# Relation rows gathered in other stages of a four-layer graph kernel, and an unread product ahead of TensorE's waits in two convolutions

**Profile.** How to read it: one execution, slowest core, us unless ns; L and a number is a source line. 1 busy time by engine, 2 the same in 40 slices (tenths; PEclk the granted TensorE clock), 3 DMA queues, 4 the chain that set the end, 5 groups by cost and what they waited for, 6 DMA issues and landing times. The chain is left out here.

```text
span 12901.6 us, 183420 instructions
## 1 busy us (share of the span) xinstructions
PE 8490.7 (66%) x60583; PEld 5914.4 (46%) x60583; DVE 4737.4 (37%) x7788; ACT 1508.0 (12%) x3044; POOL 7677.2 (60%) x7146
## 2 busy tenths in 40 slices
PE   5266500199956987896697995455445457777777
PEld 4144300044433543454353664445445456666666
DVE  6399700355551221222223223333333333333333
ACT  0067500000020010001001000000000011111112
POOL 3479866455316534643742443777777717777775
PEclk9965555599978988998896997666666658888889
DMA  9434411366636855775674874222222334443342
GB/s 210 160 157 193 172 42 43 81 191 188 177 108 176 234 170 180 211 230 177 182 228 131 241 229 148 52 52 52 53 52 53 50 57 120 120 119 119 118 118 89
DMA packets 1431775, 1769.17 MB, mean 137 GB/s; under 512 B 785415, under 2 KB 920577, under 8 KB 1427944
## 3 DMA queue, kind: packets, MB, share of 16 engines
q1 hardware_dynamic: 975761, 1361.55, 35.4%
q0 software_dynamic: 235216, 339.01, 10.5%
q10 hardware_dynamic: 220352, 61.87, 2.0%
HBM read 1374.27 MB, written 417.34 MB: 139 GB/s over the span
## 5 line engine op out<-in xcount | busy, mean ns | idle before, releaser
L881 PE MATMUL ps<-tx 125*64 125x512 fp8e4 x36000 | 3989.0, 384 | 481.0 <-DVE acc L829 297.3
L881 PEld LDWEIGHTS ps<-tx 125*64 125x64 bf16 x36000 | 2299.5, 111 | 2156.1 <-issue 640.0
L1121 POOL DMA_INDIRECT record<-tx,more x1664 | 1649.7, 991 | 1491.3 <-DVEq L1105 787.0
L1868 POOL DMA_INDIRECT tx<-table,tx x1792 | 1755.0, 979 | 613.3 <-issue 544.6
L2123 POOL DMA_INDIRECT tx<-u_table,idx_slot x1664 | 1674.0, 1006 | 682.8 <-issue 500.1
L556 POOL DMA_INDIRECT work<-in_L_gnn_rel_embed,tx x800 | 1555.1, 1944 | 533.6 <-DMA related<-work 262.5
L1883 PE MATMUL ps<-tx 128*64 128x100 f32 x3584 | 913.8, 355 | 1264.9 <-DMA tx<-table,tx 1264.9
L1883 PEld LDWEIGHTS ps<-tx 128*64 128x64 f32 x3584 | 643.6, 214 | 1307.9 <-issue 1307.9
L2177 PEld LDWEIGHTS ps<-tx 128*128 128x128 f32 x3328 | 862.5, 332 | 226.4 <-issue 193.1
L1909 DVE TENSOR_TENSOR acc<-acc,ps 64x100 f32 x1792 | 447.7, 250 | 1378.8 <-DVE acc L1909 1331.6
L1884 PE MATMUL ps<-tx 128*64 128x100 f32 x3584 | 890.2, 347 | 0.0
(11 more groups left out here) (274 smaller groups left out, 9239.7 us busy)
## 6 DMA issues: line engine op xcount, KB each, us to landing
tx<-pairs SPq DMA_DIRECT2D x1200, 640.0 KB
tx<-in_dst SPq DMA_DIRECT2D x207, 512.0 KB, 3.7
pairs<-acc SPq DMA_DIRECT2D x13, 6400.0 KB, 16.8
pairs<-tx SPq DMA_DIRECT2D x12, 6400.0 KB, 16.8
record<-x SPq DMA_DIRECT2D x16, 3808.0 KB
tx<-record SPq DMA_DIRECT2D x224, 272.0 KB, 3.0
tx<-related ACTq DMA_DIRECT2D x208, 256.0 KB, 6.2
tx<-pairs SPq DMA_DIRECT2D x100, 320.0 KB
```

The lines of the kernel that those rows point to most:

```text
L881: ins = nc.tensor.matmul(k.ps[64 * h:64 * h + 64, o, :], parts[:, part, at, :], k.pieces[slot][0:M, h, b, :], start=at + part == 0, stop=a ...
L1121: nc.gpsimd.indirect_dma_start(k.record[:, :], bass.IndirectOffsetOnAxis(k.q_index[:, s, u:u + 1], 0), k.q_record[:, s, u, :], None).then_ ...
L1868: nc.gpsimd.indirect_dma_start(k.b_rows[:, s, u, :], None, k.table[0:k.n, :], bass.IndirectOffsetOnAxis(k.b_index[:, s, u:u + 1], 0)).then ...
```

**Old kernel.**

- time, median of 3 (lowest to highest): 12912.63 us (12910.31 to 12931.46)
- profiled execution, its own time; its span: 12903.36 us; 12901.6 us
- TensorE busy (matmul): 8490.7 us, 66%
- GpSimd busy: 7677.2 us, 60%
- VectorE busy: 4737.4 us, 37%
- ScalarE busy: 1508.0 us, 12%
- mean DMA rate over the span: 139 GB/s

**Reference program.**

```python
# x: 12500 x 64; 212500 edges sorted by dst (200000 random ones and a self-loop for each node)
h = relu(layernorm(x)); x = x + L0(h)   # out = h + sum over edges of relu(h[src] / sqrt(deg src * deg dst)) * w
h = relu(layernorm(x)); x = x + L1(h)   # four GCN convolutions over the same graph, 64-128-64-128-64 wide
h = relu(layernorm(x)); x = x + L2(h)   # below
h = relu(layernorm(x)); x = x + L3(h)   # messages by an MLP on (h[src], h[dst], edge_attr), summed; an MLP on the sums

def L2(h):                              # rel_embed: 500 x 64, edge_type: 212500
    msg = (h[src'] + rel_embed[edge_type]) * edge_weight[:, None]
    return segment_sum(msg, dst', 12500)   # here dst' = src and src' = dst of the edge list, so not sorted
```

**Patch.** The 208 groups of relation rows are gathered elsewhere: 20 instead of 28 while the sources are counted, none instead of 72 while the adjacency is built, 92 instead of 60 in dense pass 0, and 32 instead of 16 in each of passes 1 to 3, there behind the scatters instead of ahead of them. From pass 0 on ScalarE issues the stores to `related`, which GpSimd issued before. Ten of the 16 transfers that fill the records with zeros (3.8 MB each) leave the preparation of the chunks and become 40 smaller ones, issued by ScalarE in pass 0 between its stores. In `convolve_wide`, which runs twice (first and third convolution), a bf16 product of 512 columns into a PSUM bank that nothing reads stands ahead of each of TensorE's three waits of a step.

```diff
-RELATED = (28, 72, 60, 16, 16, 16)
+RELATED = (20, 0, 92, 32, 32, 32)
+FILLED_EARLY = 6
+FILLS = 40
...
@@ prepare_chunks
-        @block.sync
-        def _(sp):
-            for j in range(6, 16):
-                sp.dma_start(k.record_fill[j, :, :, :], k.zero_rows.unsqueeze(1).to_broadcast([P, 14, 8 * REC])).then_inc(k.late_loaded, 16)
@@ build_adjacency
-        @block.gpsimd
-        def _(pool):
-            gather_relations_written_out(nc, k, pool, 1)
@@ gather_relations (before: fetch and store both on pool, fetch of one slot, then store of the other)
+    def fetch_all(pool):
+        with pool.Fori(0, count // 2) as i:
+            for s in range(2):
+                pool.wait_ge(kept[s], 16 * i + 1)
+                pool.sem_inc(k.paced, 1)
+                nc.gpsimd.tensor_copy(k.related_at[:, s, :], types[:, bass.ds((2 * i + s) * U, U)]).then_inc(copied, 1)
+                pool.wait_ge(copied, made + 2 * i + s + 1)
+                pool.sem_inc(k.paced, 1)
+                for u in range(U):
+                    nc.gpsimd.indirect_dma_start(ring[:, s, u, :], None, k.rel_embed, bass.IndirectOffsetOnAxis(k.related_at[:, s, u:u + 1], 0)).then_inc(fetched[s], 16)
+
+    def keep_all(act, beside=None):
+        def keep(i):
+            for s in range(2):
+                act.wait_ge(fetched[s], 16 * U * (first // 2 + i + 1))
+                act.sem_inc(k.paced, 1)
+                act.dma_start(k.related[bass.ds(first + 2 * i + s, 1), :, :].rearrange("a p c -> (a p) c"), ring[:, s, :, :].rearrange("p u f -> p (u f)")).then_inc(kept[s], 16)
...
+        with act.Fori(0, FILLS if beside else count // 2) as i:
+            keep(i)
+            if beside:
+                beside(i)
...
@@ sum_dense
                 ranks.load(act)
+                act.wait_ge(ranks.col_made, 5)
+                relations.keep_all(act, ranks.fill)
                 ranks.store(act)
             if places:
                 places.load(act)
                 places.fill_all(act)
+                if relations:
+                    relations.keep_all(act)
...
                 pool.wait_ge(ranks.loaded, 32)
-                gather_relations(nc, k, pool, 2, k.r_types, k.related_ring[1])
+                relations.fetch_all(pool)
             if places:
                 places.scatter_all(pool)
+                if relations:
+                    relations.fetch_all(pool)
@@ rank_records
+    def fill(i):
+        nc.scalar.dma_start(k.record_rest[bass.ds(i, 1), :, :, :].rearrange("a p t c -> (a p) t c"), k.r_fill.unsqueeze(1).to_broadcast([P, 4, 7 * REC])).then_inc(filled, 16)
@@ place_records, scatter_all
-        if side + 2 < len(RELATED):
-            gather_relations(nc, k, pool, side + 2, k.q_types, k.related_ring[2])
@@ convolve_wide
+def keep_busy(nc, k):
+
+    still, moving = k.ident[:, :].bitcast(BF16)[:, 0:64], k.ident[:, :].bitcast(BF16).unsqueeze(1).to_broadcast([P, 2, 2 * P])
+    nc.tensor.matmul(k.ps[0:64, 7, :].rearrange("p (a c) -> p a c", a=2), still, moving, start=True, stop=True, skip_group_check=True)
...
             def to_hidden(q, i, o):
+                keep_busy(nc, k)
                 pe.wait_ge(scaled, q + 1)
...
             def to_out(q, i, o):
+                keep_busy(nc, k)
                 pe.wait_ge(kept if residual else relued, q + 3)
...
             def turn(q, i, o):
+                keep_busy(nc, k)
                 pe.wait_ge(t_ready, q + 5)
```

More of the change, by code:

```diff
@@ L148, in load_and_index @@
                  for pad, of in zip(k.edge_pad, (a.src, a.dst, a.edge_type_500))]
-        k.late_loads = len(late) + 16
+        k.late_loads = len(late) + FILLED_EARLY
         k.late = late
@@ L326, in _ @@
                 sp.dma_start(to, of).then_inc(k.late_loaded, 16)
-            for j in range(6):
+            for j in range(FILLED_EARLY):
                 sp.dma_start(k.record_fill[j, :, :, :], k.zero_rows.unsqueeze(1).to_broadcast([P, 14, 8 * REC])).then_inc(k.late_loaded, 16)
@@ L569, in gather_relations_written_out, with gather_relations @@
         pool.wait_ge(out[s], 16 * ((first + count) // 2 + 1))
-def gather_relations(nc, k, pool, stage, types, ring):
+def gather_relations(nc, k, stage, types, ring):
     first, count = sum(RELATED[0:stage]), RELATED[stage]
-    fetched, out, copied = k.related_in, k.related_out, k.related_step
+    fetched, copied = k.related_in, k.related_step
+    kept = phase_sems(nc, k, *(f"related_kept_{s}" for s in range(2)))
     made = sum(RELATED[2:stage])
[L578 to L602, removed]
@@ new lines, in gather_relations @@
+    r = Names()
+    def fetch_all(pool):
[8 more added lines that the diff above has]
+                    nc.gpsimd.indirect_dma_start(ring[:, s, u, :], None, k.rel_embed, bass.IndirectOffsetOnAxis(k.related_at[:, s, u:u + 1], 0)).then_inc(fetched[s], 16)
@@ new lines, in keep_all @@
+    def keep_all(act, beside=None):
[4 more added lines that the diff above has]
+                act.dma_start(k.related[bass.ds(first + 2 * i + s, 1), :, :].rearrange("a p c -> (a p) c"), ring[:, s, :, :].rearrange("p u f -> p (u f)")).then_inc(kept[s], 16)
+        for s in range(2):
+            act.sem_inc(kept[s], 1)
+        with act.Fori(0, FILLS if beside else count // 2) as i:
+            keep(i)
+            if beside:
+                beside(i)
+        if beside:
+            with act.Fori(FILLS, count // 2) as i:
+                keep(i)
+        for s in range(2):
+            act.wait_ge(kept[s], 16 * (count // 2) + 1)
@@ L605, in place_windows @@
+    r.fetch_all, r.keep_all = fetch_all, keep_all
+    return r
 def place_windows(nc, k):
@@ L772, in sum_dense @@
     places = place_records(nc, k, side) if side else None
+    relations = None
+    if side < 4:
+        relations = gather_relations(nc, k, side + 2, k.q_types[:, 0:RELATED[side + 2] * U] if side else k.r_types, k.related_ring[2 if side else 1])
     with nc.Block() as block:
@@ L913, in rank_records @@
     r = Names()
-    r.loaded = loaded
+    r.loaded, r.col_made = loaded, col_made
+    filled, = phase_sems(nc, k, "rank_filled")
+    def fill(i):
+        nc.scalar.dma_start(k.record_rest[bass.ds(i, 1), :, :, :].rearrange("a p t c -> (a p) t c"), k.r_fill.unsqueeze(1).to_broadcast([P, 4, 7 * REC])).then_inc(filled, 16)
     def load(act):
@@ L921, in store @@
     def store(act):
+        act.wait_ge(filled, 16 * FILLS)
         act.wait_ge(ranked, 1)
@@ L931, in prepare @@
         nc.vector.memset(k.r_zero, 0.0).then_inc(col_made, 1)
+        nc.vector.memset(k.r_fill, 0.0).then_inc(col_made, 1)
         dve.wait_ge(loaded, 32)
-        dve.wait_ge(col_made, 4)
+        dve.wait_ge(col_made, 5)
     def select(dve, n):
@@ L955, in clear @@
     def clear(pe):
-        pe.wait_ge(col_made, 4)
+        pe.wait_ge(col_made, 5)
         for a in range(2):
@@ L978, in count @@
             ins.then_inc(before, 1)
-    r.load, r.store, r.prepare, r.select, r.finish, r.clear, r.count = load, store, prepare, select, finish, clear, count
+    r.load, r.store, r.prepare, r.select, r.finish, r.clear, r.count, r.fill = load, store, prepare, select, finish, clear, count, fill
     return r
@@ L1059, in load @@
             more = sum(RELATED[0:side + 2]) * U
-            act.dma_start(k.q_types, k.side[2, :, more:more + RELATED[side + 2] * U].bitcast(I32)).then_inc(loaded, 16)
+            act.dma_start(k.q_types[:, 0:RELATED[side + 2] * U], k.side[2, :, more:more + RELATED[side + 2] * U].bitcast(I32)).then_inc(loaded, 16)
         else:
-            act.dma_start(k.q_types, k.side[2, :, 0:16 * U].bitcast(I32)).then_inc(loaded, 16)
+            act.dma_start(k.q_types, k.side[2, :, 0:32 * U].bitcast(I32)).then_inc(loaded, 16)
         act.wait_ge(loaded, 96)
@@ L2397, in bass_four_graph_layers @@
     k.record_fill = k.record[0:k.tiles_sorted * P, :].rearrange("(j p q v) c -> j p q (v c)", j=16, p=P, v=8)
+    k.record_rest = k.record[FILLED_EARLY * P * 14 * 8:k.tiles_sorted * P, :].rearrange("(i p t v) c -> i p t (v c)", i=FILLS, p=P, t=4)
     k.record_groups = k.record[0:k.tiles_sorted * P, :].rearrange("(g u p) c -> g u p c", u=U, p=P)
@@ L2507, in bass_four_graph_layers @@
         k.r_zero = half(work, 2256, 4 * m)
+        k.r_fill = cut(work, 2506, 7 * REC)
         k.r_types = cut(more, 1024, RELATED[2] * U).bitcast(I32)
@@ L2517, in bass_four_graph_layers @@
         k.q_hi, k.q_lo, k.q_dst, k.q_rank = half(more, 0, placed), cut(more, placed // 2, placed), cut(more, 3 * placed // 2, placed), cut(more, 5 * placed // 2, placed)
-        k.q_types = cut(more, 7 * placed // 2, 16 * U).bitcast(I32)
-        k.q_index = cut(more, 7 * placed // 2 + 16 * U, SLOTS * U).bitcast(I32).rearrange("p (s u) -> p s u", s=SLOTS)
+        k.q_types = cut(more, 7 * placed // 2, 32 * U).bitcast(I32)
+        k.q_index = cut(more, 7 * placed // 2 + 32 * U, SLOTS * U).bitcast(I32).rearrange("p (s u) -> p s u", s=SLOTS)
         k.q_off, k.q_product = cut(work, 0, U * m), cut(work, 1000, U * m)
```

**Predicted.** GpSimd alone bounds the stages that groups leave, TensorE the convolutions. Terms -98, -830, -20, -297, +1065 and +10 sum to -170 us; with -40 for the convolutions the forecast is 12700 us, range 12590 to 12810.

**Outcome.** The edit saved 2.2% of the run time.

The changed kernel takes 12619.59 us (median of 4, 12614.13 to 12630.35), against 12911.47 us (12892.35 to 12931.46) for the kernel before on the same chip: a ratio of 0.9775 with a 95% interval of 0.9758 to 0.9792, some 290 us faster. The profiled execution's span is 12612.3 us. The forecast was 12700 us.

The account below looks back on a forecast made before the run.

Parts of the forecast that it names:

- The gathers were the whole tail of the adjacency stage: End of the adjacency stage: GpSimd works alone for 830 us, and all of that goes.
- Gathers behind the scatters are added in full: Ends of passes 1 to 3: 32 groups follow the last scatters with nothing beside them, adding 1065 us over three passes.
- The wait at the front of passes 1 to 3 goes: Passes 1 to 3: gathers ahead hold back scatters, VectorE and TensorE; the 297.3 us of waits for the addition should go.
- 32 more groups fit under pass 0: Dense pass 0: without store waits 92 groups take 1010 us, under the matmuls; 10 us added for fuller DMA engines.
- the forecast's other outcome: Pass 0: stores queued behind ScalarE's fills hold groups at 16 us, 92 take 1470 us, total about 13030; slower given 0.06.
- Fewer fills in the preparation of the chunks: Chunk preparation: it loses transfers that fill the DMA engines (share 0.97 over 120 us), taken as 20 us saved.
- The products in the two convolutions: Two convolutions: -100 us if added products raise the clock (a little over half), about +40 if not; taken as -40.

**Why the prediction was right, and where its sum was off.**

The main cause of the 290 us is that GpSimd's gathers left stages in which they alone set the end. The adjacency stage went from 1709 to 864 us and the counting of the sources from 403 to 306. Of the 80 groups that left these two, 32 went under the matmuls of dense pass 0, which takes 1111 us as before, and 48 went behind the scatters of passes 1 to 3, where all engines but GpSimd stand still. That took back 1054 us, against 327 us that these passes gained at their front; the net loss there is 728 us.

- **The gathers were the whole tail of the adjacency stage** (forecast -830 us, measured -845): right. What the forecast did not ask is why 850 us of VectorE's work hid only three of the 72 groups. With only eight groups put back into the stage it grew by 59 us: a gather that started beside VectorE's unbroken work stood for 786 us and ended 0.8 us after VectorE's last operation. With a pause of some 4 us per span in VectorE, the longest gather took 17 us, ended 0.85 us into the pause while TensorE and ScalarE were still busy, and nothing was left behind the stage. So beyond the first three groups, which passed, gathers in that stage are held until VectorE stops, and cost their full time behind it unless VectorE lets them in; the pauses themselves cost 94 us. The Trainium skill says, in SBUF — State Buffer, Who interferes with whom, that VectorE and GpSimd share a port pair under an exclusive lock and that an operation of VectorE with two inputs in SBUF contends with a GpSimd instruction that reads SBUF. By that rule a gather, which reads its indices from SBUF, contends with this stage's two-input products, and the trace agrees for the held gather only: it shows a wait through more than a thousand such operations, not through one, and 24 gathers just before it that passed beside the same operations.
- **Gathers behind the scatters are added in full** (forecast +1065 us, measured +1054): right, at 356 us of GpSimd alone behind pass 1. Put ahead of the scatters, still 32 groups a pass, the three passes took 374 us less and the whole 12258 us: TensorE then waits 219 us for an addition and the tail is 31 us. The three passes together are then still 354 us longer than in the kernel before, which had 16 groups a pass ahead. So emptying the first two stages is what gained, and the order behind the scatters gave 374 us of it away. The expectation for that run was 470 us, too much by 96. In its pass 1 the gathers ended 7 us later than expected, GpSimd then waited 8.5 us until ScalarE, after its last store, had loaded the first records, and TensorE resumed 440 us into the pass instead of 419; the rest stays open.
- **The wait at the front of passes 1 to 3 goes** (forecast -297 us, measured -327): right, mis-sized by 30 us. The waits for the additions are gone as forecast, one of 97 to 101 us in each pass. The sum left out the matmuls after such a wait, which took longer: in the 10 us behind that of pass 1 the granted clock was 0.79 in the mean, between its levels of 0.50 and 1.00, and in the next 10 us 1.00. TensorE's busy time in the three passes fell by 23 us together (pass 1's largest group from 791.9 to 781.2 us).
- **32 more groups fit under pass 0** (forecast +10 us, measured -1): right. ScalarE's stores are what makes them fit: with the stores back on GpSimd a group took 14.4 us instead of 11.2 and the pass 245 us more. The fills between ScalarE's stores did no harm: GpSimd waited 7.4 us for stores in the whole pass. So the forecast's other outcome, stores held up at 16 us a group, did not come. Its 16 us were read from a stretch of 960 us whose first 50 us hold no gather; 60 groups took 910 us there, 15.2 each.
- **Fewer fills in the preparation of the chunks** (forecast -20 us, measured -39): the term was mis-sized. With the fills back the stage took its old 165 us. They delay the landing of 25 gathers that follow one after another: VectorE waits 64.5 us for rows with them and 25.4 without, which is the whole 39 us. The forecast had a guess here, no price for a landing.
- **The products in the two convolutions** (forecast -40 us, a weighing of -100 with a higher clock and +40 without): the clock did rise, from 0.50 (1.2 GHz) to 1.00 (2.4 GHz), and the convolutions lost 68 us. Taken out, both went back to 139 and 154 us at 0.50. The measured -68 us is neither outcome; that the weighed -40 us lies within 30 us of it is luck of the weighing, not a price that held. The -100 us was too much: a product takes 0.40 us at the higher clock, as much as the forecast had put on it at the lower one, and the 150 products kept TensorE busy for 63 us of the two convolutions. Dense pass 4 gave 14 us back besides, which the forecast did not have. In TensorE: Matmul & The Clock Gate, What's actually happening, the Trainium skill says that the low clock is the default and activity releases it. The trace agrees that added work raised it, though TensorE was busy 115 of 128 us of the first convolution at 0.50 before it was added.

The total was forecast as -210 us and came out as -290: the adjacency, the front of the passes, the preparation and the convolutions each gave 15 to 30 us more than their terms, and pass 0 and the tails cost 11 us less each; pass 4 and the stages that the change doesn't touch took 15 and 19 us back. Nearly all terms missed on the same side, so the time came out only 30 us above the lower end of the forecast's range.

**What to carry to other kernels.**

Before work moves from one stage to another, ask of each stage what ends last there: GpSimd's gathers were worth their full time where they left a tail, nothing under a stage bound by TensorE, and their full time again behind the last scatter. An engine that is paced by others to the end of a stage is the wrong one to give work behind it; ahead of the pacing, the others run on for as long as their buffers last (here TensorE for 221 us). Gathers placed beside an unbroken run of VectorE operations with two inputs may be held until it ends, as one was here for 786 us, so count them as serial until a trace shows them passing, and let the engine that has nothing else to do issue the stores.

**What the runs showed of the hardware that was not expected.**

- A GpSimd gather of some 1 us stood for 786 us beside VectorE's back-to-back two-input products, while 24 gathers just before it had passed beside the same operations at about 1.5 us each. The held one was each time the first after GpSimd had waited 11 to 18 us for a store; why a gather in a stream gets in and that one doesn't stays open.
- Dense pass 4, behind the third convolution, takes 888.3 to 891.4 us in the six executions with the products, and 874.3 and 875.3 us in the two without. TensorE's granted clock is 0.97 in five of seven stretches of 100 us of that pass in the changed kernel; with the products taken out it is 1.00 in five and 0.97 or 0.98 in two. Windows of about the same part of the pass, with the products and without:

```profile
6952.00:7052.00 100.00, 96.36 (x866) 48.99 (x864) 25.27 (x44) 2.16 (x15) 35.94 (x37) 0.97 0.72 216
```

```profile
7035.00:7135.00 100.00, 96.67 (x898) 62.84 (x896) 28.86 (x50) 2.15 (x15) 39.22 (x40) 1.00 0.77 223
```

The same time holds 866 matmuls in one and 898 in the other, and the weight loads (PEld) are busy for 49 us and for 63. Taking the products out brought the shorter pass back, so they bring it about; how is open. Dense pass 2, behind the first convolution, doesn't show it (845.5 us to the end of its additions with them, 844.0 without).
